# Four graph layers on eight cores: the first pair's v in PSUM bank 5, its bias added by VectorE, layer 2's key bias as a 257th column, and new orders

## The edit

The first pair's v is written into PSUM bank 5 instead of bank 0, so `scores` of graphs 0 and 1 no longer wait for its copy. The bias of v is added by VectorE while it copies v out of PSUM, for all four pairs; before, ScalarE copied v and the bias came in after the projection, as the product `bvo` on TensorE and the sum `bo_sum` on VectorE. `bv` is now loaded as a row broadcast to 128 partitions (128 KB) instead of a column. Layer 2's query bias is written by ScalarE as a 257th column beside its weights, so that `gram` gives the key bias as its own 257th column, in banks 5 and 6; `bias2` loses four of its ten matmuls. `M` gets a tile of its own. The order of the loads and the lists of all four engines are new in full; the heads of three of them are shown.

```diff
 ORDER = {
     "P": (
-        "qk@0 v@0 scores@0 bW scores@1 bvo bWT qk@2 probsT0@0 probsT1@0 M@0 v@2 ctx@0 wa scores@2 o@0 gram probsT1@1 probsT0@1 bias2 sT@0",
...
+        "qk@0 bW scores@0 v@0 scores@1 bWT qk@2 probsT0@0 probsT1@0 M@0 v@2 wa ctx@0 scores@2 gram Dinv@0 o@0 probsT1@1 probsT0@1 bias2",
+        "ctx@1 scores@3 sT@0 M@1 probsT1@2 probsT0@2 o@1 y1@0 v@4 z@0 qk@4 sT@1 Dinv@1 ctx@2 scores@4 x2T@0 o@2 u@0 probsT1@3 probsT0@3 M@2",
...
     "A": (
-        "x0_high@0 wv_high qk@0 x0_high@2 v@0 wo_high exp1@0 bWc exp0@0 exp1@1 bW exp0@1 probsT0@0 probsT1@0 qk@2 v@2 ctx_high@0 w1l_high",
...
+        "x0_high@0 qk@0 q2 wv_high x0_high@2 bWc exp0@0 exp1@0 bW wo_high exp1@1 probsT0@0 probsT1@0 M@0 qk@2 wa exp0@1 ctx_high@0 wv2_high",
...
     "V": (
-        "wqk@0 x0_low wqk@1 wqk@2 wqk@3 qbias mask1@0 mask0@0 rsum1@0 mask1@1 mask0@1 rsum0@0 bo HT@0 wa w2c rsum0@1 rsum1@1 sumadj",
...
+        "wqk@0 x0_low wqk@1 wqk@2 wqk@3 qbias mask0@0 mask1@0 v@0 rsum0@0 mask1@1 HT@0 rsum1@0 mask0@1 w2c wa Dinv@0 rsum1@1 v@2 sumadj",
+        "mask1@2 rsum0@1 ctx_low@0 mask0@2 M@0 res1@0 rsum1@2 t1@0 stats1@0 wa_sum HT@1 rsum0@2 mask0@3 x1@0 ctx_low@1 a1T@0 den@0 mask1@3",
...
 LOADS = (
-    "x0T0 wq0 wk0 wq1 wk1 wv bv cols x0T1 b1l adj0 w2 wo w1l x0T3 b1h rows adjT x0T2 x0_0 adj wv2 wqk2 x0_2 w1 bv2",
+    "x0T0 wq0 wk0 wq1 cols wk1 w2 wv adj0 x0T1 bv w1l adjT wo rows wqk2 adj x0T3 bv2 wv2 x0T2 x0_0 x0_2 b1l w1 b1h",
 )
...
-        bv_col, bo_rows = sb("bv_col", [128, KD]), sb("bo_rows", [128, DIM])
+        bv_rows = sb("bv_rows", [128, DIM])
...
-        M = wqk2_raw[:, :].rearrange("p m c (h k) -> p (m c h) k", h=2)
+        M = sb("M", [128, GRAPHS, N])
...
+        def b_v(g):
+
+            return bank(0 if g else 5, 2, DIM)
...
             def x0b_pair(g):

-                pool.wait_ge(signal("bo_rows"), 1)
+                pool.wait_ge(signal("loaded_rows"), 16)
                 pool.wait_ge(signal("loaded_x0_0" if g == 0 else "loaded_x0_2"), 16)
-                nc.gpsimd.tensor_tensor(x0[:, g:g + 2], x0[:, g:g + 2], bo_rows[:, :].unsqueeze(1).to_broadcast([128, 2, DIM]),
+                nc.gpsimd.tensor_tensor(x0[:, g:g + 2], x0[:, g:g + 2], row("bo").unsqueeze(1).to_broadcast([128, 2, DIM]),
                                         ALU.add).then_inc(signal("x0b"), 2)
...
                 for j in range(2):
-                    last = split_terms(bank(0, 2, DIM)[:, j], lambda l, c: x0s[:, g % 4 + j, l, c, :], lambda r, c: wvo_s[:, r, 0, c, :], KD)
+                    last = split_terms(b_v(g)[:, j], lambda l, c: x0s[:, g % 4 + j, l, c, :], lambda r, c: wvo_s[:, r, 0, c, :], KD)
...
             def scores(g):

                 r, j = (g // 2) % 2, g % 2
                 pe.wait_ge(signal("qkT"), 2 * (g // 2) + 2)
-                pe.wait_ge(signal("v"), 2 * (g // 2) + 2)
+                if g > 1:
+                    pe.wait_ge(signal("v"), 2 * (g // 2) + 2)
...
             def sT(g):

                 pe.wait_ge(signal("s8"), g + 1)
+                if g == 0:
+                    pe.wait_ge(signal("gram"), 1)
...
-            def bvo(_):
-
-                pe.wait_ge(signal("loaded_wo"), 16)
-                pe.wait_ge(signal("loaded_bv"), 16)
-                for c in range(KD):
-                    last = nc.tensor.matmul(b_l1(0)[:, 0:DIM], bv_col[:, c:c + 1].to_broadcast([128, 128]), wvo_raw[:, 1, c, :], start=(c == 0), stop=(c == KD - 1))
-                last.then_inc(signal("bvo_written"), 1)
-
             def wa(_):

                 pe.wait_ge(signal("wa_col"), KD)
-                pe.wait_ge(signal("bo_rows"), 1)
+                pe.wait_ge(signal("v"), 2)
                 for c in range(KD):
                     last = nc.tensor.transpose(b_l1(0)[:, 128 * c:128 * c + 128], wa_col[:, c:c + 1].to_broadcast([128, 128]), ident[:, :])
                 last.then_inc(signal("wa_written"), 1)
             def gram_of(_):

                 pe.wait_ge(signal("loaded_wqk2"), 16)
+                pe.wait_ge(signal("q2_bias"), 1)
+                pe.wait_ge(signal("wa_copied"), 1)
                 for c in range(KD):
                     for o in range(KD):
-                        last = nc.tensor.matmul(bank(6, KD, DIM)[:, c], wqk2_raw[:, 1, o, 128 * c:128 * c + 128], wqk2_raw[:, 0, o, :],
+                        last = nc.tensor.matmul(ps[:, 5 + c, 0:DIM + 1], wqk2_raw[:, 1, o, 128 * c:128 * c + 128], wqk2_raw[:, 0, o, :],
                                                 start=(o == 0), stop=(o == KD - 1))
                 last.then_inc(signal("gram_written"), 1)


                 pe.wait_ge(signal("loaded_cols"), 16)
                 pe.wait_ge(signal("gram"), 1)
-                for m, b in ((0, "bk2"), (1, "bq2")):
-                    for c in range(KD):
-                        at = WIDE * (2 * m + c)
-                        for o in range(KD):
-                            nc.tensor.matmul(b_l2(0)[:, at:at + 128], wqk2_raw[:, m, o, 128 * c:128 * c + 128],
-                                             col(b, KD)[:, o:o + 1].to_broadcast([128, 128]), start=(o == 0), stop=(o == KD - 1))
-                at = 4 * WIDE
+                for c in range(KD):
+                    for o in range(KD):
+                        nc.tensor.matmul(b_l2(0)[:, WIDE * c:WIDE * c + 128], wqk2_raw[:, 0, o, 128 * c:128 * c + 128],
+                                         col("bk2", KD)[:, o:o + 1].to_broadcast([128, 128]), start=(o == 0), stop=(o == KD - 1))
+                at = KD * WIDE
                 for o in range(KD):
                     last = nc.tensor.matmul(b_l2(0)[:, at:at + 128], col("bq2", KD)[:, o:o + 1].to_broadcast([128, 128]),
                                             col("bk2", KD)[:, o:o + 1].to_broadcast([128, 128]), start=(o == 0), stop=(o == KD - 1))
...
+            def q2_bias(_):
+                act.wait_ge(signal("loaded_cols"), 16)
+                nc.scalar.activation(wqk2_raw[:, 0, :, DIM], col("bq2", KD), ACT.Copy).then_inc(signal("q2_bias"), 1)
+
             def gram_copy(_):
                 act.wait_ge(signal("gram_written"), 1)
-                nc.scalar.activation(gram[:, :], bank(6, KD, DIM), ACT.Copy).then_inc(signal("gram"), 1)
+                nc.scalar.activation(gram[:, :], ps[:, 5:7, 0:DIM], ACT.Copy)
+                key_row = ps[:, 5:7, DIM].unsqueeze(2).to_broadcast([128, KD, 2])
+                nc.scalar.activation(wv2_raw[:, :, 0:2], key_row, ACT.Copy)
+                nc.scalar.activation(wv2_s[:, 0, :, 0:2], key_row, ACT.Copy).then_inc(signal("gram"), 1)

             def bias2(_):
                 act.wait_ge(signal("bias2_written"), 1)
-                results = bank(6, 5, WIDE)[:, :, 0]
+                results = bank(6, 3, WIDE)[:, :, 0]
                 nc.scalar.activation(u_bias[:, :], results[:, 0:2], ACT.Copy)
-                nc.scalar.activation(qk_const[:, :], results[:, 4:5], ACT.Copy)
-                nc.scalar.activation(wv2_raw[:, :, 0:2], results[:, 2:4].unsqueeze(2).to_broadcast([128, KD, 2]), ACT.Copy)
-                nc.scalar.activation(wv2_s[:, 0, :, 0:2], results[:, 2:4].unsqueeze(2).to_broadcast([128, KD, 2]), ACT.Copy).then_inc(signal("bias2_copied"), 1)
+                nc.scalar.activation(qk_const[:, :], results[:, 2:3], ACT.Copy).then_inc(signal("bias2_copied"), 1)

...
-            def v_pair(g):
-                act.wait_ge(signal("v_written"), g // 2 + 1)
-                if g > 2:
-                    act.wait_ge(signal("ctx_written"), g - 2)
-                nc.scalar.activation(v[:, g % 4:g % 4 + 2], bank(0, 2, DIM), ACT.Copy).then_inc(signal("v"), 2)
...
-            def bo_sum(_):
-
-                dve.wait_ge(signal("bvo_written"), 1)
-                dve.wait_ge(signal("loaded_rows"), 16)
-                nc.vector.tensor_tensor(bo_rows[:, :], b_l1(0)[:, 0:DIM], row("bo"), ALU.add).then_inc(signal("bo_rows"), 1)
...
             def bias2_low(_):
-                dve.wait_ge(signal("bias2_copied"), 1)
+                dve.wait_ge(signal("gram"), 1)
...
             def M_trio(trio):

                 dve.wait_ge(signal("Dinv_written"), trio + 1)
-                dve.wait_ge(signal("bias2_copied"), 1)
...
+            def v_pair(g):
+
+                dve.wait_ge(signal("v_written"), g // 2 + 1)
+                dve.wait_ge(signal("loaded_bv"), 16)
+                if g > 2:
+                    dve.wait_ge(signal("ctx_written"), g - 2)
+                nc.vector.tensor_tensor(v[:, g % 4:g % 4 + 2], b_v(g), bv_rows[:, :].unsqueeze(1).to_broadcast([128, 2, DIM]), ALU.add).then_inc(signal("v"), 2)
```

More of the change, by code:

```diff
@@ L123, in pipeline_program @@
         w1l_raw = sb("w1l_raw", [128, KD, DIM])
-        wqk2_raw = sb("wqk2_raw", [128, 2, KD, DIM])
+        wqk2_raw = sb("wqk2_raw", [128, 2, KD, DIM + 1])
         wv2_raw = sb("wv2_raw", [128, KD, DIM + 2])
@@ L261, in _ @@
                 "wk0": (wqk_raw[:, 1, 0], wqk[:, 1, :, 0:128]), "wk1": (wqk_raw[:, 1, 1], wqk[:, 1, :, 128:DIM]), "wv": (wvo_raw[:, 0], wvo[:, 0]),
```

(16 more changed lines are left out.)

## The computation

```python
# x: 64 graphs x 128 nodes x 256 features, adj: 64 x 128 x 128, float32
x = layernorm(x + L0(x, adj)); x = layernorm(x + L1(x, adj))
x = layernorm(x + L2(x, adj)); x = layernorm(x + L3(x, adj))

def L0(x, adj):                       # 8 heads of 32
    q, k, v = (heads(x @ W.T + b) for W, b in ((Wq, bq), (Wk, bk), (Wv, bv)))
    attn = softmax((q @ k.T) * 32 ** -0.5 * (adj + adj))
    return join(attn @ v) @ Wo.T + bo

def L1(x, adj):
    s = x @ w @ a
    A = exp(leaky(8 * tanh((s[:, None] + s[None, :]) / 8))) * adj
    return (A / A.sum(-1) * adj.sum(-1)) @ x @ w

def L2(x, adj):
    e = adj * exp((x @ Wq.T + bq) @ (x @ Wk.T + bk).T)
    return (e / e.sum(-1)) @ (x @ Wv.T + bv)

def L3(x, adj):                       # H = (adj != 0); M = Dinv H Binv H^T
    h = layernorm(relu(M @ (x @ W1.T) + b1)) * gamma + beta
    return M @ (h @ W2.T) + b2 + x
```

## The kernel as it stood

| | |
|---|---|
| time, median of 3 runs | 141.51 us (140.38 to 141.53) |
| profiled execution | 140.41 us |
| its span, slowest core (all cores 137.2 to 138.6) | 138.6 us |
| TensorE matmul busy | 128.4 us (93%), 1118 matmuls |
| VectorE busy | 110.2 us (80%) |
| ScalarE busy | 90.0 us (65%) |
| GpSimd busy | 91.8 us (66%) |
| granted TensorE clock, mean of each core | 0.978 to 0.998 |
| DMA on the load queue | 7.88 MB, nearly all in the first 30 us |

### Profiler output for the unedited kernel

The page is one execution under the profiler, slowest core; times in us unless marked ns, Lnnn a source line. Parts: engine busy times, 40 slices in busy tenths (PEclk is TensorE's granted clock), DMA queues, the critical chain, the costliest instruction groups (busy, mean ns, idle before and its releaser), DMA issues.

```text
span 138.6 us, 3892 instructions; the slowest of 8 cores (137.2 to 138.6 us)
## 1 busy us (share of the span) xinstructions
PE 128.4 (93%) x1118; PEld 116.9 (84%) x1118; DVE 110.2 (80%) x476; ACT 90.0 (65%) x302; POOL 91.8 (66%) x178
## 2 busy tenths in 40 slices
PE   5995799999999999999999999999999999999840
PEld 5994689989899989999889979899989998887820
DVE  0450639979989999978999989999798698998971
ACT  4136379899899999998889967544734371614200
POOL 4012183293896999998979995858976388445741
PEclk9999869999999999999999999999999999999996
DMA  3998999960000000000000000000000101100112
GB/s 60 217 95 235 293 252 230 348 254 1 0 5 0 2 2 0 7 0 7 0 0 5 0 2 0 2 5 0 2 2 5 38 0 38 43 12 25 40 38 76
DMA packets 5400, 8.12 MB, mean 59 GB/s; under 512 B 898, under 2 KB 3458, under 8 KB 5380
## 3 DMA queue, kind: packets, MB, share of 16 engines
q1 hardware_dynamic: 5380, 7.88, 21.6%
HBM read 6.83 MB, written 1.05 MB: 57 GB/s over the span
## 4 chain that ended last, share of the span: by engine, by line
PE 41%; POOL 30%; issue 13%; DMA 7%; SPq 3%; DVE 1%; POOLq 1%; DVEq 0%
PE ps L446 17%; DMA w_raw<-w_dram 7%; POOL probs L340 7%; POOL rstd L357 5%; POOL w_s L295 3%; SPq L271 3%; POOL vareps L349 3%; POOL x2s L295 3%; PE ps L680 2%; PE ps L503 2%; PE ps L563 2%; PE ps L492 2%; POOL x2b L398 2%; PE ps L597 2%; PE ps L630 2%
## 5 line engine op out<-in xcount | busy, mean ns | idle before, releaser
L821 ACT ACTIVATE probs<-probs,neg_max 128x128 f32<-128x128 f32 x64 | 24.8, 396 | 0.8 <-DVE neg_max L1041 0.8
L340 POOL TENSOR_TENSOR probs<-probs,rsum 128x512 f32<-128x512 f32 x16 | 16.8, 1059 | 8.0 <-DVE rsum L1048 8.0
L1036 DVE CUSTOM_DVE_ANT_0 probs<-ps,adj_s 128x128 f32<-128x128 f32 x64 | 14.7, 286 | 6.5 <-PE ps L492 6.5
L357 POOL TENSOR_TENSOR rstd<-vareps,minus_half 128x1 f32<-128x1 f32 x32 | 18.0, 564 | 1.9
L349 POOL TENSOR_TENSOR vareps<-mv,eps 128x1 f32<-128x1 f32 x32 | 7.2, 226 | 12.9 <-DVE mv L1020 12.6
L1025 DVE TENSOR_SCALAR x<-x,mv,rstd 128x256 f32<-128x256 f32 x32 | 13.3, 421 | 3.0 <-POOL rstd L357 2.9
L1014 DVE BATCH_NORM_STATS2 stats<-x 128x6 f32<-128x256 f32 x32 | 13.5, 421 | 0.3
L446 PE MATMUL ps<-w_s,hs 128*128 128x256 f32 x96 | 13.0, 285 | 0.0
L446 PE MATMUL ps<-w_s,mxs 128*128 128x512 f32 x48 | 12.5, 395 | 0.0
L821 ACT ACTIVATION_READ_ACCUMULATOR probs<-probs,neg_max 128x1 f32 x64 | 12.4, 194 | 0.0
L446 PE MATMUL ps<-x0s,wqk_s 128*128 128x256 f32 x96 | 12.4, 285 | 0.0
(11 more groups left out here) (162 smaller groups left out, 367.5 us busy)
## 6 DMA issues: line engine op xcount, KB each, us to landing
x0T<-xT_dram SPq DMA_DIRECT2D x4, 256.0 KB, 8.5
w_raw<-w_dram SPq DMA_DIRECT2D x2, 512.0 KB, 12.4
out_dram<-x SPq DMA_DIRECT2D x8, 128.0 KB, 1.9
x<-x_dram SPq DMA_DIRECT2D x1, 768.0 KB, 14.6
wqk_raw<-wqk_dram SPq DMA_DIRECT2D x4, 128.0 KB, 4.2
wvo_raw<-wvo_dram SPq DMA_DIRECT2D x2, 256.0 KB, 7.8
adjT_s<-adjT_dram SPq DMA_DIRECT2D x1, 512.0 KB, 10.4
wqk_raw<-wqk_dram SPq DMA_DIRECT2D x1, 512.0 KB, 13.5
```

Of the source, the lines that this page charges most:

```text
L340: nc.gpsimd.tensor_tensor(probs[:, r, s], probs[:, r, s], rsum[:, r, s].to_broadcast([128, 4, N]), ALU.mult).then_inc(signal(f"probs{half} ...
L357: power = nc.gpsimd.tensor_tensor(rstd[n][:, r:r + 1], vareps[n][:, r:r + 1], minus_half[:, :], ALU.pow)
L821: last = nc.scalar.activation(probs[:, r, slot, :], probs[:, r, slot, :], ACT.Exp, bias=neg_max[:, r, slot:slot + 1], accum_out=row_sum[:, ...
L1036: last = nc.vector.tensor_tensor_reduce(probs[:, r, slot, :], ps[:, slot // 2, N * (slot % 2):N * (slot % 2) + N], adj_s[:, g], 1.0, LOWES ...
```

## Expected

TensorE was taken to bound the kernel, busy 128.4 of 138.6 us. Gains of 2.0 (waits), 1.9 (matmuls) and 0.3 (clock) less 1.0 us gave 3.2 us, from 141.5 to 138.3 us, range 135.8 to 141.0 us.

## Timing with the edit

Run time went up by 6.6%.

The changed kernel takes 150.72 us (median of 4 runs, lowest 149.85), the kernel before 141.52 us beside it. The ratio is 1.066, with a 95% interval of 1.055 to 1.077. The predicted time was 138.3 us. The profiled execution took 151.18 us; its slowest core has a span of 149.4 us, the others 142.4 to 148.2 us.

What follows compares the result with a forecast made beforehand.

Steps and rivals of the forecast that it cites:

- The three waits of the head: Head: TensorE's waits for v's weights (1.7 us), v's copy (0.8) and graph 0's mask (0.5) shrink to about 1 us, gaining 2.0.
- The matmuls that go: TensorE: the product for v's bias goes (1.1 us) and four of ten bias2 matmuls (0.8 of 2.0 us), gaining 1.9.
- The clock no longer falls: Head: the gap let the clock fall to 0.71; without the gap perhaps 0.3 us more is gained.
- v's copy on VectorE and the later x: v's copy moves to VectorE, nearly as full as TensorE from 40 to 60 us, and x0 loads later: 1.0 us lost.
- The copies of v themselves: VectorE: v's copy, 0.61 us a pair, moves there from ScalarE; counted within the 1.0 us taken back.
- The orders were counted as neutral: Engine lists and loads: no term of their own beyond the head's gains and the 1.0 us for v's copy and later x0.
- the gap in the head: TensorE's first gap in the head: bW, 2 us of matmuls, was to stand there in the new order.
- The strongest other way: Load-bound head: graph 0 waits for w2, v's weights, x0; VectorE's copies delay masks; 143 us; slower by over 1%: 0.11.

## Afterwards

### Why the prediction was wrong

The main cause of the slowdown is the new order of the loads against the new lists: x of the first two graphs landed at 33.9 us instead of 23.5 us, GpSimd stood 4.8 us for it with graph 1's probabilities behind it, and TensorE stood 4.3 us (3.0 to 5.9 us over the cores), with a mean granted clock of 0.70 from 30 to 40 us, partly at the lower of its two levels. With x and layer 2's value weights (wv2) moved up in the order, and nothing else changed, the time fell from 150.7 to 145.1 us, which is 5.7 of the 9.2 us lost (the ratio to before from 1.066 to 1.022); with x alone moved it was 147.9 us, as TensorE then waited for wv2. The rest, 3.5 us, lies in the body, from the scores of graph 4 to the end, and comes from the new lists: with the old ones the body took 93.1 to 93.2 us under either order of the loads, with the new ones 96.5 to 98.7 us under all four orders tried. With v copied by ScalarE in both, it took 92.9 to 93.0 us with the old lists and 96.4 to 97.9 us with the new ones.

**The three waits of the head shrink from 3.0 to about 1 us, 2.0 us gained.** Right in the main: the wait for v's copy (0.8 us) went and that for v's weights fell from 1.7 to 0.5 us, while that for a mask rose from 0.5 to 0.7 us on seven cores and to 2.1 us on the slowest. TensorE began the scores of graph 2 at 25.1 us in the median of the cores, 27.7 us before: 2.6 us earlier. With the two loads moved up it began those of graph 4 at 43.5 us, 1.5 us ahead of the kernel before. w2 ahead of v's weights did no harm in the new list. It does in the old one: the new order of the loads alone took the kernel before to 145.3 us, with 4.4 us of waiting for v's weights.

**The matmuls that go are worth 1.9 us.** They went, but the metric gained nothing. The sum took four of ten products as 0.8 of 2.0 us, but those 2.02 us hold only eight of the ten, of which four went, so the term was 1.0 us and the sum of both 2.1 us. The work is gone from TensorE: it was busy 126.7 instead of 128.4 us with the old lists, the old loads and v copied by ScalarE without its bias. The time was 140.8 us, a ratio of 0.998 (0.993 to 1.004) to before; the median core ended about 0.5 us earlier, and the slowest one of the profiled execution had waited 2.2 us for VectorE in the head. Why the slowest core kept nothing of it is not shown beyond that wait.

**The clock no longer falls, perhaps 0.3 us.** On the slowest core the fall from 10 to 15 us (0.71) went, to 1.00. But new ones came there: 0.66 from 20 to 25 us behind a wait of 2.1 us, 0.70 from 30 to 40 us around that of 4.3 us, and 0.83 from 90 to 100 us behind a wait of 1.8 us. Before, the clock fell on three of the eight cores; now it fell on seven from 30 to 40 us and on four from 90 to 100 us, and those four took 98.1 us for the body, the others 96.5 to 97.1 us. TensorE was idle for 8.0 us more than before, and its remaining work took 2.8 us longer, with 12 matmuls less.

**v's copy on VectorE and the later x cost 1.0 us together.** This is the step that failed: late loads alone cost 5.7 us. The prediction saw that x was loaded later and gave it part of one microsecond, without working out when it would land. It could have been: before, the load was issued at 10.84 us and took 12.7 us, with 3.9 MB ahead of it; the new order puts wqk2, adj, wv2 and the two bias rows, 1.4 MB by the sizes of the loads, in front as well. The loads up to x moved at about 0.18 MB per us before (4.1 MB by 23.5 us), so 1.4 MB are an estimated 8 us, and x was due at 31 to 32 us. Its consumer, GpSimd's addition of the bias, had begun at 28.0 us before, so x had 4.5 us to spare and the new order took 8. It landed at 33.9 us, and at 29.5 to 33.0 us on the other cores. The broadcast row of bv has little part in it: x landed as late (28.4 to 33.9 us) with the new order of the loads in the kernel before, which has no such row, and as early as before (21.3 to 25.1 us) with the row in the old order.

**The copies of v themselves** were counted by their duration, 0.6 us each. They took 0.69 us each. In the old lists four of them on VectorE cost 4.9 us (145.8 against 140.8 us with ScalarE's copies, whose kernel leaves v's bias out): on six cores the body took 95.6 to 96.0 us instead of 93.0 us, with the scores of graph 6 waiting 1.7 us on the slowest core until VectorE came to the copy, and 98.0 and 99.1 us on two cores where the clock then fell to 0.83. With the new lists and the two loads moved up, taking them off VectorE changed nothing that could be measured (143.5 and 145.0 us against 143.6 to 145.6 us). A copy costs what waits for it where it stands in the list, not how long it takes.

**The orders were counted as neutral**, beside the gap in the head. This is the second step that failed. With the loads moved up TensorE still idled for 3.5 us from 40 to 100 us on every core, where it had idled for 0.1 us. Two places are shown: b1's low part came late on VectorE (1.3 us), and w2's low part on GpSimd fell together with a norm on VectorE that TensorE needed (1.7 us). With both moved earlier that idle time fell to 1.9 us and the body to 95.5 to 96.0 us, by about 1.1 us on the cores with a full clock and by 2.7 us on the two where it had fallen. But three cores lost time in the head of that run, and the time, 144.3 us, can't be told from 145.1 us. Of the 1.9 us left, 1.4 us are one new wait, for a norm of graph 1 that the moved low part of w2 held up.

**The strongest other way** was that x, w2 and v's weights would come late and VectorE's copies of v delay its masks, with 143 us. Its mechanism was the right one for x; w2 and v's weights came in time, and its size was too small: moving two loads was worth 5.7 us, and the clock and the spread between cores are in that. The cores of the kernel before ended within 1.4 us of each other, those of the changed one within 7.0 us, and the metric is the slowest.

### What to carry to other kernels

When a change reorders loads, work out for each moved one when it will land (its issue, the bytes put ahead of it, the rate in that stretch) and set that beside the moment when its first consumer is ready; an engine that works its list in order passes one late load on to everything behind it. A list of stages and an order of loads are one schedule: the new lists (with the changed stages) took 147.7 us with the old order of the loads, and the old lists 145.3 us with the new order, against 141.5 us for the old pair. And in a kernel whose time is its slowest core, a head that lives from loads just in time costs the core with the worst luck.

### What the runs showed of the hardware

A norm on VectorE, x minus mean times rstd over 128x256 float32 in SBUF, takes 0.40 us in the median. The norm of x before layer 3's first product of graph 2 took 2.49 us, in every kernel with the new lists and w2's parts unmoved. Timelines of the changed kernel, VectorE, GpSimd and TensorE:

```profile
91.29 2.49 DVE L1016 TENSOR_SCALAR x<-x,mv,rstd 128x256 f32<-128x256 f32 x1
```

```profile
91.29 2.34 POOL L299 TENSOR_TENSOR w_s<-w2c,w_s 128x1024 fp32r<-128x1024 f32 x1
```

```profile
93.84 0.71 PE L604 MATMUL ps<-M,x 128*128 128x128 f32 x4 [1.75 <-DVE x L1016]
```

The norm lasts as long as GpSimd's difference of 128x1024 elements that begins with it, and ends just behind it. In the kernel before the same operation of GpSimd ran from 67.94 to 70.35 us beside masks, statistics and sums of VectorE, none over 0.5 us, and no norm fell into it; its longest norm took 0.62 us. With the old lists and the changed stages a norm began 0.7 us into the same operation (70.30 to 72.67 us), took 1.82 us and ended 0.15 us behind it. The Trainium skill, "SBUF — State Buffer", section "SBUF: two separate sides", says that VectorE and GpSimd share a pair of ports as an exclusive lock. GpSimd's operations take it, and VectorE's if they are in a 2-port mode or, against a GpSimd operation that reads SBUF, have two inputs in SBUF; it is held for the whole instruction, and the one that comes second "fully blocks". By that rule a norm beside a GpSimd operation of 2.34 us would take up to that and its own 0.4 us, an estimated 2.7 us, and the trace agrees with its 2.49 us, as far as GpSimd's spans, which are rough, can show it. That the norm meets the rule's condition is inferred from its time; the trace doesn't show its mode.

Issuing a load took longer once many were under way: each issue took 0.4 to 0.5 us in the first 5 us, and in the changed kernel one took 2.47 us from 7.95 us on and two together 5.53 us from 19.12 us on. In the kernel before the longest took 1.35 us on the slowest core, and up to 2.35 us on the others. So a load further down the order is issued later as well as served later: x, 22nd instead of 20th and with 1.4 MB more ahead of it, at 19.12 instead of 10.84 us (14.5 to 19.1 instead of 10.3 to 12.7 us over the cores). That the queue's filling lengthens the issues is inferred from their times.
